# Four stacked graph layers: one turn of the pipeline re-ordered on TensorE, VectorE, ScalarE and GpSimd, with other PSUM banks

### What is the reference?

```python
# x: (128, 128, 256), adj: (128, 128)
def _L0(x, W1, W2, b):          # W1 = W2 = adj
    A = einsum('od,bdn->bon', W1, x);  C = einsum('od,bdn->bon', W2, x) + b[None, :, None]
    return max(relu(A[:, :, None, :] + (C - A)[:, :, :, None]), axis=-1)
def _L1(x, adj, weight, bias):
    return einsum('bnd,do->bno', einsum('nm,bmd->bnd', adj, x), weight) + bias
def _L2(x, w_qkv, w_proj, ...): # layer a
    attn = einsum('bhnd,bhmd->bhnm', q, k) * scale
    attn = softmax(where(mask == 0, -inf, attn))
    o = einsum('bhnm,bhmd->bhnd', attn, v)...  @ w_proj + b_proj
    return o + layernorm(o) * ln_gamma + ln_beta
def _L3(x, adj, Wq, ...):       # layer c
    scores = einsum('bqhd,bkhd->bhqk', q, k) / sqrt(HD) + (1.0 - adj) * -1e9
    return einsum('bhqk,bkhd->bqhd', softmax(scores), v)... @ Wo + bo
x = _layernorm(x + _L0(...)); x = _layernorm(x + _L1(...))
x = _layernorm(x + _L2(...)); x = _layernorm(x + _L3(...))
```

### What was edited?

The calls inside one turn stand in another order on all four engines, and most uses have another PSUM bank. On TensorE the scores of layer a now stand directly before the values of both layers, and behind the values (the last one, `values("a", 1, 1)`, opens the next turn) come the turns of layer c. Some stages are taken one turn later than before (`l1_neighbours` at 1 instead of 0, `transpose_input("c")` at 5 instead of 4, `project_out("a")` at 4 instead of 3, `project_out("c")` at 7 instead of 6, and what drains them), so that the deepest lag, the store's, is 9 turns instead of 8. The endings, written out by hand, are re-ordered in the same way. No product, drain or size is added or left out. `warm_bank` and `LIST_END` (0) are added, and nothing calls the one or is changed by the other; `wait_bank` skips a use that already holds its bank.

```diff
@@ -24,17 +24,18 @@
 
 
 PERIOD = 2
+LIST_END = 0
 HEAD = 10
-LAST_LAG = 8
+LAST_LAG = 9
 
 
 
 S_BANKS = (2, 3, 4, 5)
 COPIES = {"oT": 2, "pT": 2, "v": 2}
 BANK = {
-    "yT": 0, "xT_c": 1, "q_c": 1, "k_c": 2, "proj_c": 0, "v_c": 0,
-    "h1": 1, "A0": 3, "xT_a": 4, "q_a": 4, "k_a": 3, "proj_a": 2,
-    "v_a": 0, "pv_c": 1, "pv_a": 0, "pv_f": 3, "proj_f": 4,
+    "yT": 2, "xT_c": 4, "q_c": 5, "k_c": 4, "proj_c": 5, "v_c": 0,
+    "h1": 0, "A0": 1, "xT_a": 3, "q_a": 5, "k_a": 1, "proj_a": 0,
+    "v_a": 1, "pv_c": 1, "pv_a": 0, "pv_f": 3, "proj_f": 4,
 }
...
@@ -374,17 +376,25 @@
 
                 waited = []
                 for k in banks_of(use):
+                    if held.get(k) == (use, num):
+                        continue
                     if k in held and held[k] not in waited:
                         before, m = held[k]
                         wait_freed(pe, before, g + (m - num))
                         waited.append(held[k])
                     held[k] = use, num
 
+            def warm_bank(n, use, g, num):
+
+                wait_bank(pe, use, g, num)
+                for _ in range(n):
+                    pe.matmul(bank(use)[:, 0:N], ident[:, :], ident[:, :], start=True, stop=True)
+
             def loop_left():
 
                 for k in held:
                     before, m = held[k]
-                    held[k] = before, m + GROUPS - HEAD - PERIOD
+                    held[k] = before, m + LOOP_END - HEAD - PERIOD
 
             def split_ready(use, num):
                 if num == 0:
@@ -580,129 +590,134 @@
             def body(at):
+                values("a", 1, 1, *at(4))
                 turn("c", 0, 0, *at(6))
                 turn("c", 0, 1, *at(6))
-                queries("c", *at(5))
                 project_v("a", *at(3))
-                l0_product(*at(0))
+                project_out("a", *at(4))
+                l1_neighbours(*at(1))
+                transpose_input("c", *at(5))
+                project_out("c", *at(7))
                 if at(2)[1] == 0:
                     bias_through_projection()
                 transpose_input("a", *at(2))
+                l0_product(*at(0))
                 keys("c", *at(5))
-                l1_weight(*at(1))
+                queries("c", *at(5))
+                project_v("c", *at(5))
+                scores("c", *at(5))
                 turn("c", 1, 0, *at(6))
                 turn("c", 1, 1, *at(6))
-                scores("c", *at(5))
+                l1_weight(*at(1))
+                keys("a", *at(2))
                 turn("a", 0, 0, *at(3))
                 turn("a", 0, 1, *at(3))
-                project_v("c", *at(5))
+                queries("a", *at(2))
+                turn("a", 1, 0, *at(3))
                 turn("a", 1, 1, *at(3))
-                turn("a", 1, 0, *at(3))
+                scores("a", *at(2))
+                values("c", 0, 0, *at(6))
                 values("a", 0, 0, *at(3))
-                values("a", 0, 1, *at(3))
-                values("c", 0, 0, *at(6))
                 values("c", 0, 1, *at(6))
-                values("a", 1, 0, *at(3))
-                values("a", 1, 1, *at(3))
                 values("c", 1, 0, *at(6))
                 values("c", 1, 1, *at(6))
-                keys("a", *at(2))
-                queries("a", *at(2))
-                project_out("a", *at(3))
-                project_out("c", *at(6))
-                transpose_input("c", *at(4))
-                scores("a", *at(2))
-                l1_neighbours(*at(0))
+                values("a", 0, 1, *at(3))
+                values("a", 1, 0, *at(3))
 
...
@@ -849,129 +864,151 @@
             def body(at):
+                drain_q("c", *at(6))
+                exps("a", 1, 1, *at(4))
+                drain_v("c", *at(6))
+                drain_pT("c", 1, 0, *at(7))
+                drain_pT("c", 1, 1, *at(7))
+                exps("c", 0, 0, *at(6))
+                exps("c", 0, 1, *at(6))
+                drain_pT("a", 0, 0, *at(4))
+                drain_pT("a", 0, 1, *at(4))
+                drain_q("a", *at(3))
+                l0_relu(*at(1))
+                drain_pT("a", 1, 0, *at(4))
+                drain_pT("a", 1, 1, *at(4))
+                exps("c", 1, 0, *at(6))
+                upper_half("pv_c", *at(7))
+                upper_half("pv_a", *at(4))
+                exps("c", 1, 1, *at(6))
+                l0_out(*at(1))
+                if at(1)[1] == 0:
+                    split_weights(1, 2)
+                if at(1)[1] == 1:
+                    split_weights(2, 5)
+                if at(1)[1] == 2:
+                    split_weights(5, N_WEIGHTS)
+                drain_pT("c", 0, 0, *at(6))
+                drain_v("a", *at(3))
+                exps("a", 0, 0, *at(3))
+                upper_half("xT_c", *at(5))
+                exps("a", 0, 1, *at(3))
+                upper_half("yT", *at(1))
                 drain_pT("c", 0, 1, *at(6))
-                exps("a", 0, 0, *at(3))
-                drain_q("c", *at(5))
-                exps("a", 0, 1, *at(3))
+                upper_half("xT_a", *at(2))
                 exps("a", 1, 0, *at(3))
-                upper_half("xT_a", *at(2))
-                exps("a", 1, 1, *at(3))
-                drain_pT("c", 1, 0, *at(6))
-                drain_pT("c", 1, 1, *at(6))
-                drain_v("a", *at(3))
-                drain_pT("a", 0, 1, *at(3))
-                drain_pT("a", 0, 0, *at(3))
-                l0_relu(*at(0))
-                drain_v("c", *at(5))
-                drain_pT("a", 1, 1, *at(3))
-                drain_pT("a", 1, 0, *at(3))
-                exps("c", 0, 0, *at(5))
-                upper_half("pv_a", *at(3))
-                upper_half("pv_c", *at(6))
-                exps("c", 0, 1, *at(5))
-                l0_out(*at(0))
-                if at(0)[1] == 0:
-                    split_weights(1, 2)
-                if at(0)[1] == 1:
-                    split_weights(2, 5)
-                if at(0)[1] == 2:
-                    split_weights(5, N_WEIGHTS)
-                drain_q("a", *at(2))
-                exps("c", 1, 0, *at(5))
-                upper_half("xT_c", *at(4))
-                exps("c", 1, 1, *at(5))
-                upper_half("yT", *at(0))
-                drain_pT("c", 0, 0, *at(5))
 
...
@@ -1272,139 +1309,147 @@
             def body(at):
+                lower_half("pv_c", *at(7))
+                lower_half("pv_a", *at(4))
+                mask("a", 1, *at(3))
+                l2_out(*at(5))
+                l3_out(*at(8))
+                invert("c", 1, *at(6))
+                l1_out(*at(2))
+                l0_statistics(*at(0))
+                lower_half("xT_c", *at(5))
+                l3_residual(*at(7))
+                l2_bias(*at(4))
+                invert("a", 0, *at(3))
+                inner_statistics(*at(4))
                 lower_half("yT", *at(1))
-                mask("a", 1, *at(3))
-                l2_scale(*at(4))
-                invert("c", 1, *at(6))
-                l0_statistics(*at(0))
-                invert("a", 0, *at(3))
+                drain_k("c", *at(5))
+                lower_half("xT_a", *at(2))
                 l0_max(*at(0))
                 if at(0)[1] == 0:
                     split_weights(0, 1)
-                drain_k("c", *at(5))
-                lower_half("xT_a", *at(2))
-                l1_residual(*at(1))
-                l2_sum(*at(4))
-                invert("a", 1, *at(3))
-                l1_statistics(*at(1))
-                if at(1)[1] == 0:
-                    first_constants()
-                    split_weights(1, 2)
                 l3_statistics(*at(7))
                 mask("c", 0, *at(5))
+                invert("a", 1, *at(3))
                 mask("c", 1, *at(5))
-                outer_statistics(*at(4))
-                lower_half("pv_a", *at(3))
-                lower_half("pv_c", *at(6))
-                l2_out(*at(4))
-                l3_out(*at(7))
+                l1_residual(*at(1))
                 drain_k("a", *at(2))
                 if at(2)[1] == 0:
                     last_constants()
                     split_weights(2, 5)
                 if at(2)[1] == 1:
                     split_weights(5, N_WEIGHTS)
-                l1_out(*at(1))
+                l1_statistics(*at(1))
+                if at(1)[1] == 0:
+                    first_constants()
+                    split_weights(1, 2)
+                l2_scale(*at(4))
+                l2_sum(*at(4))
                 invert("c", 0, *at(5))
-                l2_bias(*at(3))
-                inner_statistics(*at(3))
-                l3_residual(*at(6))
-                lower_half("xT_c", *at(4))
+                outer_statistics(*at(4))
                 mask("a", 0, *at(2))
 
...
@@ -1534,61 +1579,62 @@
             def body(at):
-                add_beta(*at(2))
+                normalise("c", 1, *at(6))
+                power("n0", *at(0))
+                add_bo(*at(5))
```

(202 more changed lines are left out.)

156 lines of the change are left out of this document (72 added, 84 removed).

### What does the profiler show before the change?

How to read it: one execution, slowest core, us unless ns; L and a number is a source line. 1 busy time by engine, 2 the same in 40 slices (tenths; PEclk the granted TensorE clock), 3 DMA queues, 4 the chain that set the end, 5 groups by cost and what they waited for, 6 DMA issues and landing times.

```text
span 1572.8 us, 57544 instructions
## 1 busy us (share of the span) xinstructions
PE 1533.0 (97%) x18309; PEld 1419.6 (90%) x18309; DVE 1450.1 (92%) x7643; ACT 1437.3 (91%) x5446; POOL 1114.6 (71%) x1353
## 2 busy tenths in 40 slices
PE   6799999999999999999999999999999999999997
PEld 5689999999999999999999999999999999999976
DVE  6689999999999999999999999999999999999987
ACT  4599999999999999999999999999999999999995
POOL 3567777777777777777777777777777777777754
PEclk9899999999999999999999999999999999999998
DMA  3000000000000000000000000000000000000000
GB/s 113 15 9 22 29 17 25 27 13 27 27 13 27 27 13 27 27 13 27 27 13 27 27 13 27 27 13 27 27 13 27 27 13 27 27 13 20 15 15 28
DMA packets 38661, 37.31 MB, mean 24 GB/s; under 512 B 3280, under 2 KB 38352, under 8 KB 38608
## 3 DMA queue, kind: packets, MB, share of 16 engines
q1 hardware_dynamic: 38608, 36.65, 7.7%
HBM read 19.86 MB, written 16.78 MB: 23 GB/s over the span
## 4 chain that ended last, share of the span: by engine, by line
POOL 49%; issue 37%; PE 6%; DVE 5%; POOLq 1%; ACT 1%; SPq 1%; DMA 0%; DVEq 0%; ACTq 0%
POOL E_a_sb L1442 8%; POOL E_c_sb L1442 7%; POOL rstd_n L1474 5%; POOL x3b L1463 5%; POOL x2b L1463 4%; POOL ox L1534 4%; POOL x1b L1463 4%; POOL rstd_nc L1474 3%; POOL rstd_no L1474 3%; PE S L427 2%; POOL ve_n L1470 1%; DVE nt_a_sb L1075 1%; PE GB L441 1%; PE PT L481 1%; POOL sh L1487 1%
## 5 line engine op out<-in xcount | busy, mean ns | idle before, releaser
L1442 POOL TENSOR_TENSOR E_c_sb<-E_c_sb,rinv_c 128x1024 f32<-128x1024 f32 x126 | 239.1, 1897 | 244.5 <-DVE rinv_c L1085 244.5
L797 ACT ACTIVATE E_a_sb<-nt_a_sb,nmax_a 128x128 f32<-128x128 f32 x1024 | 399.1, 405 | 0.9 <-DVE nmax_a L1075 0.8
L797 ACT ACTIVATE E_c_sb<-nt_c_sb,nmax_c 128x128 f32<-128x128 f32 x1008 | 394.5, 405 | 1.0 <-DVE nmax_c L1075 1.0
L1442 POOL TENSOR_TENSOR E_a_sb<-E_a_sb,rinv_a 128x1024 f32<-128x1024 f32 x128 | 242.9, 1898 | 114.5 <-DVE rinv_a L1085 114.5
L1075 DVE CUSTOM_DVE_ANT_0 nt_a_sb<-S,bias_a 128x128 f32<-128x128 f32 x1024 | 225.7, 286 | 0.7 <-issue 0.7
L1075 DVE CUSTOM_DVE_ANT_0 nt_c_sb<-S,bias_c 128x128 f32<-128x128 f32 x1024 | 222.0, 287 | 2.1 <-issue 2.1
L797 ACT ACTIVATION_READ_ACCUMULATOR E_a_sb<-nt_a_sb,nmax_a 128x1 f32 x1024 | 207.5, 203 | 0.0
L797 ACT ACTIVATION_READ_ACCUMULATOR E_c_sb<-nt_c_sb,nmax_c 128x1 f32 x1008 | 203.9, 202 | 0.0
L827 ACT COPY pT_sba<-PT 128x512 f32<-128x512 f32 x256 | 138.3, 594 | 35.0 <-PE PT L481 34.9
L481 PE MATMUL PT<-ident,E_a_sb 128*128 128x128 f32 x1024 | 138.2, 278 | 7.1 <-POOL E_a_sb L1442 7.1
L827 ACT COPY pT_sb<-PT 128x512 f32<-128x512 f32 x254 | 135.9, 593 | 1.5 <-PE PT L481 1.3
(11 more groups left out here) (185 smaller groups left out, 5092.3 us busy)
## 6 DMA issues: line engine op xcount, KB each, us to landing
x<-in_x_dram SPq DMA_DIRECT2D x64, 256.0 KB, 2.7
out_dram<-out_sb SPq DMA_DIRECT2D x63, 256.0 KB, 2.2
whole_wqkv<-in_L_gnn_w_qkv_dram SPq DMA_DIRECT2D x1, 768.0 KB, 6.8
whole_w<-in_L_gnn_weight_dram SPq DMA_DIRECT2D x1, 256.0 KB, 3.1
whole_wp<-in_L_gnn_w_proj_dram SPq DMA_DIRECT2D x1, 256.0 KB, 6.4
whole_wo<-in_L_gnn_Wo_dram SPq DMA_DIRECT2D x1, 256.0 KB, 6.7
whole_wq<-in_L_gnn_Wq_dram SPq DMA_DIRECT2D x1, 256.0 KB, 6.9
whole_wk<-in_L_gnn_Wk_dram SPq DMA_DIRECT2D x1, 256.0 KB, 6.6
```

The costliest lines, as they stand in the source:

```text
L797: last = act.activation(of(E[L], num)[:, u, h, :], of(nt[L], num)[:, u, h, :], ACT.Exp, scale=-1.0, bias=of(nmax[L], num)[:, u, h:h + 1], ...
L1442: pool.tensor_tensor(of(E[L], num)[:, u, :, :], of(E[L], num)[:, u, :, :], rinv[L][:, u, :].unsqueeze(2).to_broadcast([P, UNIT_HEADS, N]), ...
```

### What were the times without the change?

| what | before |
|---|---|
| median of 3 runs | 1572.4 us (1570.2 to 1574.87) |
| the profiled execution | 1574.6 us, its span 1572.8 us |
| granted TensorE clock, mean | 0.992 |
| TensorE matmul (PE) busy | 1533.0 us, 97% |
| TensorE weight load (PEld) busy | 1419.6 us, 90% |
| VectorE (DVE) busy | 1450.1 us, 92% |
| ScalarE (ACT) busy | 1437.3 us, 91% |
| GpSimd (POOL) busy | 1114.6 us, 71% |

### What happened to the run time?

Slower: a run takes 1.6% more time than it did.

The changed kernel takes 1597.83 us (median, 1596.06 to 1600.58) beside 1572.62 us of the kernel before on the same chip: a ratio of 1.0162, 95% interval 1.014 to 1.0184. It is 25.2 us slower, against a forecast of 1565 us and outside the range of 1548 to 1583 us.

The account below looks back on a forecast made before the run. The prediction took TensorE to bound the kernel. It counted 0.14 us gained per turn, times 64 or 9 us, and about 2 us in the ending, and forecast 1565 us, with a range of 1548 to 1583 us.

Parts of the forecast that it names:

- TensorE bounds the kernel: Steady stretch, 700 to 900 us: TensorE is busy for 199.70 of 200 us, so it sets the time.
- The change can alter only the cost of going from one kind of product to the next, and waits: Whole kernel: no product is added or removed, so only passages between kinds of product and waits can change.
- VectorE has about 1.2 us of slack in each turn: Steady stretch: VectorE and ScalarE have 10 and 11 us left in 200, about 1.2 us a turn.
- The strongest way to the other side: Each turn: scores wait for the queries' drain or a bank waits for a's masks; 0.3 us, 1583 us; slower 0.27.
- The seams: TensorE in each turn: 0.22 us less pausing, 0.08 us more for entering fp32r; net 0.14, times 64 is 9 us.
- half of two pauses: TensorE, after a's scores (0.23 us) and after the values (0.2 us): half counted as real, about 0.22 us less.
- The additional entry into fp32r: TensorE in each turn: fp32r is entered five times instead of four, 0.08 us more.
- The turn is 23.8 us: Steady stretch: a wait came 21 times in 500 us, so 23.8 us a turn; 64 turns fill nearly the whole time.
- The deeper lag gives back 2 us at the end: Ending: TensorE is busy for only 58.36 of the last 73 us, so the deeper lag should gain about 2 us.
- The sum itself: Whole kernel: gains of 9 us in the turns and about 2 us in the ending, with 1565 us forecast.

### Why was the prediction wrong?

The prediction was 1565 us, and the kernel took 1597.8. The main cause of the measured outcome is a collision between VectorE and GpSimd. On VectorE the new order puts the normalisation behind layer 2 (two 128x256 `tensor_scalar` from SBUF to SBUF) directly behind a reciprocal that lets GpSimd start its 1.96 us product over E (the softmaxed matrix, times the reciprocals of its sums). The pair then takes 2.27 us instead of 0.73 in every turn, the turn grows from 23.64 to 24.10 us, and the kernel from 1572.6 to 1597.8 us. With those two calls on VectorE exchanged and nothing else touched, the changed kernel took 1563.7 us with a turn of 23.50 us. With the collision made in the kernel before, by putting the reciprocal ahead of the pair there, that kernel took 1675.7 us. With the changed order kept and the pair written in another form (`scalar_tensor_tensor`), the pair took 2.47 us and the kernel 1610.9. So the collision is shown as the cause; that it is a matter of shared memory ports is not measured here.

- **TensorE bounds the kernel.** This fits the kernel before (199.70 of 200 us busy) and the changed order without the collision (200.00 of 200). In the changed kernel as it is, VectorE is at 196.99 of 200 and TensorE waits on it, 0.31 us before the transpose of a's input and 0.77 us before the keys of c.
- **The change can alter only the cost of going from one kind of product to the next, and waits; VectorE has about 1.2 us of slack in each turn.** This is the step that failed. It took the instructions' durations as fixed, since no product or size was changed, and so put longer ones at nothing. But VectorE's order was made anew against GpSimd's, and a duration there depends on what GpSimd does at that moment: 0.73 us became 2.27. The 1.54 us more used up the slack (10.6 us idle in 200 without the collision, 3.0 with it, or 0.9 us of a turn), and the rest, about 0.65 us, is near what the turn grew by, from 23.50 to 24.10.
- **The strongest way to the other side.** The prediction named waits of the scores for a drain of the queries, or a bank wait for the masks of a, at 1583 us. The wait for the queries' drain is there, but with a pause of 0.17 us, no more than scores had before; the masks' bank wait didn't appear. The slower side came from VectorE and GpSimd, a pair of engines that the prediction didn't set beside each other.
- **The seams (the passages from one kind of product to the next) give 0.14 us per turn, times 64 is 9 us.** Right per turn: in the loop, the changed order without the collision takes 23.50 us instead of 23.64. That is 7.6 us in 54 turns. That this kernel as a whole was also 9 us faster than the one before is luck, for its start was 15.9 us shorter and its ending 14.8 us longer. The parts of the 0.14 were not all right either. The prediction counted half of two pauses as gained, the one behind the scores of layer a (0.23 us) and the one behind the values (0.20 us). Scores directly before values leave 0.13 us between the weight loads of the two (779.48 to 779.61), where before there were 0.23 us behind the scores and 0.17 us before the values. The pause behind the values stayed: 0.20 us before the transposes of E of layer c. A new one, 0.24 us in the changed kernel and 0.15 without the collision, stands before the values' projection of a, which waits for a bank that VectorE drains. The additional entry into fp32r is there (0.32 us for the first pair instead of 0.24). That the parts add up to 0.14 is thus in part luck, and no run took single seams apart.
- **The Trainium skill on the seams.** "TensorEngine Tiling (Array Packing)", section "Key Properties", says that a change of the tiling mode drains TensorE. The traces agree as far as they go: weight loads pause 0.17 us where scores (32 rows) follow full-size products, and 0.13 us from scores to values (32 columns).
- **The turn is 23.8 us.** A little off: counted over 43 turns it is 23.64 us. That a wait came 21 times in 500 us fits any turn between 22.7 and 25 us.
- **The deeper lag gives back 2 us at the end.** The ending went the other way. From the scores of layer a in the loop's last turn to the end, the kernel before took 106.6 us, the changed one 121.3, and the changed one without the collision 121.4. The prediction put the start at nothing; up to the same scores in the last turn before the loop it took 189.9 us before, 176.1 changed and 174.0 without the collision. In the first 100 us the mean granted clock was 0.91 before and 0.97 changed, which may be a part of that. Which of the deeper lag, the new order and the hand-written ending did what is open: no run took start or ending apart.
- **The sum itself.** 1572.4 less 9 and 2 is 1561 us; the forecast of 1565 stands 4 us above it, and no term was given for that.

Where it could be read beforehand: in the kernel before, all three normalisations of a turn (776.93 to 779.56) lay in a stretch of 2.95 us in which GpSimd waited for a reciprocal of layer c (`invert("c", 0)`), and the diff moves one of them directly behind the other one (`invert("c", 1)`), which starts GpSimd's next product over E. In the waits that stretch is idle time of an engine that isn't the bottleneck; it was also time in which nothing could stop VectorE's instructions.

### What carries over to other kernels?

When an order is changed on VectorE and GpSimd, lay the two timelines side by side. Two forms of VectorE instruction were stopped here by a GpSimd product over 1024 columns: a `tensor_scalar` between SBUF tensors and a `scalar_tensor_tensor` with both tensors in SBUF. The one that came second stood still until the product was nearly through. An instruction that releases such a product belongs behind them, not ahead of them; here that exchange was worth 34 us. A short GpSimd instruction did little harm: beside its power over 128x2 numbers (784.38 to 785.20 in the changed kernel) a pair kept its 0.73 us, and the power took 0.82 us instead of 0.69.

What a standstill costs isn't told by the engine's total work. The same 1.54 us cost 0.6 us a turn where there was slack, and 1.6 us where a bank's drain stood directly behind it, plus 0.12 us in the mean by turns in which TensorE's granted clock fell.

### What did the runs show of the hardware that I had not expected?

- Two-tensor `scalar_tensor_tensor`, with a broadcast [128, 1] column as its second tensor, is stopped beside a GpSimd product as `tensor_scalar` is (it lasts 2.12 us beside a product of 2.03), while `bn_stats` on one SBUF tensor (0.75 us a pair) isn't.
- The standstill falls on one side: GpSimd's product took 1.96 to 2.03 us instead of 1.90, while VectorE's pair took three times as long.
- TensorE goes from scores of 32 rows to values of 32 columns with a pause of 0.13 us in the weight loads, no more than from scores of layer c to full-size transposes (0.13); where scores follow transposes it is 0.17 us.
